# A transformer's group loop written out, with GpSimd's pieces halved and its copies replaced by rings of buffers

## The diff under test

The loop over the steps is written out on every engine, so that the group number is a constant everywhere. The turned context has a ring of three buffers, and each user reads the buffer of its group. There are two row buffers `RW`, taken in turn; ScalarE writes the normalised rows straight into them. GpSimd's masking of the keys and its scatter are each cut into two halves in different slots; `pairs` loses its products with the weights to a piece of its own (`weights_of`) two slots later; the bias sum `XB[0]` comes two slots later. The transposes that give the gates their input, and the work on the keys and the gates that shares their bank, change places. In the expert stage `tmp` now lies in a part of `km`, which is free there.

```diff
-        CT = sb("CT", [P, GROUP, P])
-        CTk = [sb(f"CTk{i}", [P, GROUP, P]) for i in range(2)]
+        CT = [sb(f"CT{i}", [P, GROUP, P]) for i in range(3)]
...
-        RW = sb("RW", [P, GROUP, WIDE])
+        RW = [sb(f"RW{i}", [P, GROUP, WIDE]) for i in range(2)]
...
-        tmp = [sb(f"tmp{i}", [P, 2, P]) for i in range(2)]
+        tmp = [km[1][:, 3, 2 * i:2 * i + 2, :] for i in range(2)]
...
-        def cycles(eng, cycle):
-
-            for t in range(-1, 3):
-                cycle(groups(t))
-            with eng.Fori(3, NG - 1) as t:
-                cycle(Groups(t, t + 1, t - 1, t, t - 2, t - 3))
-            for t in range(NG - 1, NG + 3):
+        def cycles(cycle):
+
+            for t in range(-1, NG + 3):
                 cycle(groups(t))
...
+            def weights_of(d_):
+
+                gp.wait_ge(rt, at(d_, "rt", 3))
                 W = wgt[1][:, :, 0:E1]
...
+            def scatter(d_, half):
+
+                row = RW[d_ % 2]
+                if half == 0:
+                    gp.wait_ge(red_s, at(d_, "red_s", 2))
+                    if d_ >= 2:
+                        gp.wait_ge(sc_d, at(d_ - 1, "sc_d", 0))
+                    nc.gpsimd.tensor_tensor(row[:, :, 2 * P:2 * P + 2], red[:, 0:2, :].rearrange("p q b -> p b q"),
+                                            onesf[:, 0:2 * GROUP].rearrange("p (b q) -> p b q", q=2),
+                                            ALU.mult).then_inc(rt, 1)
+                    nc.gpsimd.tensor_tensor(idrow[:], idrow[:], step512[:], ALU.add).then_inc(rt, 1)
+                    gp.wait_ge(rt, at(d_, "rt", 12))
+                    nc.gpsimd.tensor_tensor(row[:, :, 2 * P + 2:2 * P + 3],
+                                            idrow[:].rearrange("p (b o) -> p b o", o=1),
+                                            onesf[:, 0:GROUP].rearrange("p (b o) -> p b o", o=1),
+                                            ALU.mult).then_inc(row_id, 1)
+                    gp.wait_ge(row_id, at(d_, "row_id", 1))
+                    gp.wait_ge(b2_s, at(d_, "b2_s", 1))
+                    nc.gpsimd.tensor_tensor(rows_done[:], onet[:], onet[:], ALU.mult)
+                for b in (2 * half, 2 * half + 1):
                     nc.gpsimd.indirect_dma_start(
                         sorted_rows[:, :], bass.IndirectOffsetOnAxis(ap=dest[:, b:b + 1], axis=0),
-                        RW[:, b, :], None, bounds_check=DUMMY - 1, oob_is_err=False).then_inc(sc_d, 16)
...
+            def mask_keys(w, nk, done, ready, g, name, many, half):
+
+                for b in (2 * half, 2 * half + 1):
...
                     if a is not None and k == 0:
                         rstd_of(a, 0)
-                    if a is not None and k == 2:
+                    if e is not None and k == 3:
+                        pairs(e)
+                    if a is not None and k == 4:
                         gp.wait_ge(x_in, at(a, "x_in", 16))
                         add_bias(0, xb0_s)
-                    if e is not None and k == 3:
-                        pairs(e)
                     if c is not None and k == 5:
                         gp.wait_ge(xa_new, at(c, "xa_new", GROUP))
                         if x is not None:
                             gp.wait_ge(x_new, tail(0, x, GROUP - 1) + 1)
                         add_bias(1, xb1_s)
-                    if c is not None and k == 6:
-                        mask_keys(0, TOK, k_s, ke_s, c, "ke_s", True)
+                    if e is not None and k == 5:
+                        weights_of(e)
+                    if c is not None and k in (7, 9):
+                        mask_keys(0, TOK, k_s, ke_s, c, "ke_s", True, int(k == 9))
                     if a is not None and k == 7:
                         rstd_of(a, 1)
                     if e is not None and k == 8:
                         places(e)
-                    if e is not None and k == 13:
-                        scatter(e)
                     if x is not None and k == 11:
                         gp.wait_ge(mzs, at(x, "mzs", 1))
                         if d_ is not None:
...
                         nc.gpsimd.tensor_tensor(mbig[:, :, 0:KEYS], mz[:],
                                                 bigt[:].rearrange("p (o k) -> p o k", o=1)
                                                 .broadcast_to([P, GROUP, KEYS]), ALU.mult).then_inc(mb_s, 1)
-                    if x is not None and k == 12:
-                        mask_keys(1, KEYS, kc_s, kce_s, x, "kce_s", False)
                     if x is not None and k == 13:
                         gp.wait_ge(x_new, tail(0, x, GROUP - 1) + 1)
                         if d_ is not None:
                             gp.wait_ge(x_new, tail(1, d_, GROUP - 1) + 1)
                         add_bias(2, xb2_s)
-                    if k == 14:
-                        copies(x, c, a)
-                    if d_ is not None and k == 15:
-                        gp.wait_ge(lb_n, tail(1, d_, GROUP - 1) + 1)
-                        gp.wait_ge(sc_d, at(d_, "sc_d", 0))
-                        nc.gpsimd.tensor_tensor(RW[:, :, 0:P], xn[3][:], onet[:].rearrange("p (o c) -> p o c", o=1)
-                                                .broadcast_to([P, GROUP, P]), ALU.mult).then_inc(rx_s, 1)
+                    if e is not None and k in (11, 13):
+                        scatter(e, int(k == 13))
+                    if x is not None and k in (12, 14):
+                        mask_keys(1, KEYS, kc_s, kce_s, x, "kce_s", False, int(k == 14))
...
-                if w == 1 and b == 0:
-                    act.wait_ge(rx_s, at(g, "rx_s", 0))
-                nc.scalar.activation(xn[k][:, b, :], X[k][:, b, :], ACT.Identity, bias=shift[w][:, b:b + 1],
+                if w == 1 and b == 0 and g >= 2:
+                    act.wait_ge(sc_d, at(g - 1, "sc_d", 0))
+                out = xn[2][:, b, :] if w == 0 else RW[g % 2][:, b, 0:P]
+                nc.scalar.activation(out, X[k][:, b, :], ACT.Identity, bias=shift[w][:, b:b + 1],
...
                 if a is not None and k == 0:
                     act.wait_ge(ctp, at(a, "ctp", 1))
-                    if not (isinstance(a, int) and a == 0):
-                        act.wait_ge(ctk_s, at(a - 1, "ctk_s", 1))
-                    nc.scalar.activation(CT[:, :, 0:KEYS], four(psA)[:, :, 0:KEYS], ACT.Copy).then_inc(cts, 1)
+                    nc.scalar.activation(CT[a % 3][:, :, 0:KEYS], four(psA)[:, :, 0:KEYS], ACT.Copy).then_inc(cts, 1)
...
                     dve.wait_ge(b2_p, at(e, "b2_p", 1))
-                    dve.wait_ge(sc_d, at(e, "sc_d", 0))
-                    nc.vector.tensor_tensor(RW[:, :, P:2 * P], four(psA), X[3][:], ALU.add).then_inc(b2_s, 1)
+                    if e >= 2:
+                        dve.wait_ge(sc_d, at(e - 1, "sc_d", 0))
+                    nc.vector.tensor_tensor(RW[e % 2][:, :, P:2 * P], four(psA), X[3][:], ALU.add).then_inc(b2_s, 1)
...
                     dve.wait_ge(red_s, at(e, "red_s", 1))
+                    if e > 0:
+                        dve.wait_ge(sc_d, at(e, "sc_d", 0))
                     nc.vector.tensor_copy(dest[:], red[:, 2, :]).then_inc(red_s, 1)
...
+                    mm(psA[:, :], xb_w[:, 0, :], XQ[:].rearrange("p b t -> p (b t)")).then_inc(qc_p, 1)
+                if x is not None and k == 10:
+                    pe.wait_ge(qc_s, at(x, "qc_s", 1))
                     if a is not None:
                         pe.wait_ge(xts, at(a, "xts", 1))
-                    mm(psA[:, :], xb_w[:, 0, :], XQ[:].rearrange("p b t -> p (b t)")).then_inc(qc_p, 1)
-                if a is not None and k == 10:
-                    pe.wait_ge(xts, at(a, "xts", 1))
-                    if x is not None:
-                        pe.wait_ge(qc_s, at(x, "qc_s", 1))
-                    mm(psA[:, 0:GROUP], ff_g1[:], pooled[:]).then_inc(g1_p, 1)
+                    mm(four(psA)[:, :, 0:KEYS], xb_w[:, 1, :], CT[x % 3][:, :, 0:KEYS]).then_inc(kc_p, 1)
                 if a is not None and k == 11:
-                    if x is not None:
-                        pe.wait_ge(kce_s, at(x, "kce_s", 1))
                     pe.wait_ge(g1r_s, at(a, "g1r_s", 1))
                     for b in range(GROUP):
...
-                if a is not None and k == 8:
+                if a is not None and k == 9:
                     if x is not None:
-                        pe.wait_ge(xqs, at(x, "xqs", 1))
+                        pe.wait_ge(qc_s, at(x, "qc_s", 1))
                     elif c is not None:
                         pe.wait_ge(v_s, at(c, "v_s", 2))
                     for b in range(GROUP):
                         pe.wait_ge(ln_n, at(a, "ln_n", GROUP + b + 1))
                         last = nc.tensor.transpose(psA[:, b * P:(b + 1) * P], xn[1][:, b, :], ident[:])
                     last.then_inc(xtp, 1)
-                if x is not None and k == 10:
-                    pe.wait_ge(qc_s, at(x, "qc_s", 1))
-                    if a is not None:
```

(8 more changed lines are left out.)

## The computation

```python
x = x + xattn0(ln(x), ctx)        # one head: softmax(q k^T) v, Wo
x = x + ffn0(ln(x))               # per sequence: top 2 of 4 gates mix Wq, Wk, Wv; 16 heads of 8; Wo
x = x + xattn1(ln(x), ctx, mask)  # 16 heads of 8, masked scores -60000
x = x + moe(ln(x))                # per token: top 2 of 8 experts, hidden 256, gelu
```

## Where the time went without the edit

| what | before |
|---|---|
| time, median of 3 runs (lowest, highest) | 1788.76 us (1784.91, 1800.54) |
| profiled execution: time, span | 1782.5 us, 1780.7 us |
| busy, share of the span: PE, DVE, ACT, POOL | 85%, 67%, 63%, 42% |
| mean granted clock of TensorE, share of full speed | 0.917 |
| TensorE busy, 0 to 100 us (loads, first group) | 43.70 us |
| TensorE busy, 600 to 850 us (steps of the loop) | 225.85 us |
| TensorE busy, 1480 to 1781 us (experts) | 238.26 us |

### Profiler output for the unedited kernel

One profiled execution on the slowest core, in us unless ns is written; L12 is line 12 of the kernel. 1 busy time (PEld: TensorE's weight loads), 2 busy tenths in 40 slices (PEclk: granted clock), 3 DMA queues, 4 the chain that ended last, 5 costly groups with the idle time before them and its releaser, 6 DMA issues.

```text
span 1780.7 us, 38503 instructions
## 1 busy us (share of the span) xinstructions
PE 1514.7 (85%) x11835; PEld 1029.6 (58%) x11835; DVE 1191.3 (67%) x3397; ACT 1114.0 (63%) x2975; POOL 749.0 (42%) x1249
## 2 busy tenths in 40 slices
PE   3487999989889899899998989899989883399998
PEld 2354565655555555556555655565656542299997
DVE  1464779788787888887777788878787753033333
ACT  1254677867777777767776767676768751155554
POOL 2213334445454444444444344545445334045555
PEclk9996899989999998989898999998989975699999
DMA  2000000000000000000000000000000001677774
GB/s 78 9 10 15 6 13 7 22 9 24 6 24 12 18 12 23 7 24 6 24 6 24 6 24 6 24 12 13 6 13 25 2 13 59 229 243 241 228 231 134
DMA packets 65767, 83.87 MB, mean 47 GB/s; under 512 B 18250, under 2 KB 35334, under 8 KB 65632
## 3 DMA queue, kind: packets, MB, share of 16 engines
q1 hardware_dynamic: 58720, 69.69, 12.3%
q0 software_dynamic: 6912, 12.75, 2.0%
HBM read 61.95 MB, written 24.10 MB: 48 GB/s over the span
## 4 chain that ended last, share of the span: by engine, by line
issue 37%; PE 27%; POOL 23%; DVE 5%; SPq 3%; ACT 2%; POOLq 1%; DMA 1%; DVEq 0%; ACTq 0%
PE psS L1241 13%; PE psA L1241 7%; POOL km L654 4%; POOL rstd L570 3%; PE psT L1483 3%; POOL XB L579 3%; POOL sorted_rows L629 2%; POOL minus L566 2%; POOL ve L567 1%; POOL prod L606 1%; PE psO L1241 1%; POOL seen L601 1%; PE psX L1241 1%; DVE nm L1089 1%; POOL rstd L559 1%
## 5 line engine op out<-in xcount | busy, mean ns | idle before, releaser
L1089 DVE TENSOR_REDUCE nm<-psS 128x4 f32<-128x512 f32 (+1 forms) x512 | 341.6, 667 | 138.8 <-PE psS L1241 107.9
L771 ACT ACTIVATE pt<-psT 128x1024 f32<-128x1024 f32 (+1 forms) x256 | 263.0, 1027 | 260.6 <-PE psT L1483 260.6
L1241 PE MATMUL psS<-km,qg 32*128 32x512 f32 (+1 forms) x1024 | 308.6, 680 | 2.7 <-DVE sd L1094 2.4
L1483 PE MATMUL psT<-ident,pr 128*128 128x128 f32 (+1 forms) x2048 | 293.7, 291 | 0.0
L784 ACT ACTIVATE pr<-psS,nm 128x128 f32<-128x128 f32 (+1 forms) x1024 | 290.9, 384 | 0.0
L1483 PEld LDWEIGHTS psT<-ident,pr 128*128 128x128 f32 (+1 forms) x2048 | 255.7, 150 | 11.9 <-issue 10.4
L566 POOL TENSOR_TENSOR minus<-zerot,mv 128x1 f32<-128x1 f32 x128 | 37.0, 289 | 421.1 <-DVE mv L954 421.1
L780 ACT ACTIVATE pr<-sd 128x512 f32<-128x512 f32 (+1 forms) x256 | 160.1, 626 | 60.2 <-DVE sd L1094 60.2
L714 POOL DMA_INDIRECT out_x<-res,where x120 | 116.5, 971 | 160.8 <-DVE res L1233 113.1
L1094 DVE TENSOR_TENSOR sd<-psS,nm 128x512 f32<-128x512 f32 (+1 forms) x256 | 172.6, 674 | 9.9
L654 POOL TENSOR_TENSOR km<-kev,rmask 128x512 f32<-128x512 f32 (+1 forms) x128 | 126.3, 1019 | 125.2 <-ACT kev L823 122.2
(11 more groups left out here) (227 smaller groups left out, 2808.0 us busy)
## 6 DMA issues: line engine op xcount, KB each, us to landing
we<-in_experts SPq DMA_DIRECT2D x120, 257.0 KB, 3.2
rw<-sorted_rows SPq DMA_DIRECT2D x60, 260.0 KB, 2.7
sorted_rows<-empty SPq DMA_DIRECT2D x29, 260.0 KB, 2.3
X<-in_x SPq DMA_DIRECT2D x16, 256.0 KB, 2.7
ctx_in<-in_ctx SPq DMA_DIRECT2D x16, 240.0 KB, 2.9
msk_in<-in_mask SPq DMA_DIRECT2D x16, 240.0 KB, 2.5
out_x<-res,where POOLq DMA_INDIRECT x120
sorted_rows<-RW,dest POOLq DMA_INDIRECT x64, 2.5
```

The lines of the kernel that those rows point to most:

```text
L771: nc.scalar.activation(pt[n % 2][0:nk], psT[0:nk].rearrange("p a (h t) -> p (a h) t", t=P), ACT.Copy).then_inc(pt_s, 1)
L1089: nc.vector.tensor_reduce(m, src, AX_X, ALU.max, negate=True).then_inc(nm_s, 1)
L1241: return nc.tensor.matmul(out, lhsT, rhs, start=start, stop=stop, **kw)
L1483: last = nc.tensor.transpose(psT[0:nk, h // 4, (h % 4) * P:(h % 4 + 1) * P], pr[n % 2][:, h, 0:nk], ident[:])
```

## Forecast, written ahead of the run

The prediction took the loop over groups as bound by TensorE, about 90% busy, lengthened by short waits among in-order engines. Its terms, 25 + 15 + 12 + 8 + 14 = 74 us, led from 1,789 to 1,715 us, range 1,672 to 1,762.

## On the chip

The edit saved 6.9% of the run time.

The changed kernel takes 1671.68 us (median of 4 runs, 1666.29 to 1678.93), the kernel before 1794.65 us in the same comparison. The ratio is 0.931, with a 95% interval of 0.923 to 0.939: 123 us less.

A forecast was written before the change was run, and what follows sets the result against it.

The forecast's parts named there:

- the turn of the loop: VectorE's 2.59 us pause at each loop turn goes when the loop is written out: 31 us over twelve turns, 25 counted.
- XB: GpSimd's residual bias sum no longer comes late, as copies leave and the scatter is halved and earlier: 29.0 us waiting, 15 counted.
- the gates' turn: Turning the gates' input a step later gives the normalised rows a whole step: 15.3 us of waiting, 12 us counted.
- the second row buffer: Takes the wait for old scatters from the row sum, on which TensorE waits 12.5 us: 8 us counted.
- a higher clock: Stretches at TensorE's lower clock, some 13 us of an 84 us step, go with the gaps: 1 us a step, 14 us.
- The strongest way to the other side: Straight code fetched all along gives each step two 2.6 us pauses, other gains lost: about 1,820 us; chance of slower 0.05.

## Looking back

### Why the prediction was right in direction and too small

The prediction was 1,715 us, from five terms: 25 us for the turn of the loop, where VectorE paused; 15 for XB, the residual sum that GpSimd made late; 12 for the gates' turn, the transposes that give the gates their input, a step later in the slots; 8 for the second row buffer; and 14 for a higher clock. Measured were 1671.7 us, 123 us less than the kernel before beside it (1794.7) and not 74 us.

**Main cause of the gain.** At the end of every step of the kernel before stood two gaps: VectorE waited 2.3 us for the residual sum XB, which GpSimd made behind its scatter, and then 2.6 us at the turn of the loop. TensorE's clock was at its lower level there, for about 10 us. With the loop written out alone the kernel took 1777.3 us, with the sum ahead of the scatter alone 1783.4 us, with both 1723.2 us, against about 1800 us: 23, 17 and 75 us. One gap closed leaves the other, and the clock stays low (0.90 and 0.92 on average, 0.93 before); with both closed it is 0.97. These two edits bring 75 of the 123 us. It is the order of sum and scatter that closes the gap at XB, not the copies that leave GpSimd: with the copies gone, but the scatter whole and ahead of the sum again, the kernel took 1739.8 us and VectorE still waited 30.9 us for XB in 900 us.

**The step that failed** is the price of the clock, "an estimate of 1 us a step gives 14 us more" (twelve steps would make 12). For the same matmuls TensorE was busy 77.2 us a step before and 72.6 us after: 4.6 us a step, 55 us in twelve, and 53 us over the whole of the two profiled executions, which lie 113 us apart. The bound to size it by was there. The prediction had 13 us of a step at the lower of two levels, one half of the other, so up to 6.5 us a step could come back, and it counted 1 us. What came is near what the clocks measured afterwards say: 0.93 means some 12 us of a step of 86 us at the lower level, 0.98 means 3 us, and half of the difference is 4.5 us.

**Idle time.** The other four terms add up to 60 us. TensorE's idle time fell from 8.8 to 3.6 us a step, 62 us in twelve. That the sums agree is luck, for the parts are others, and they can't be added one by one:

- The pause at the loop's turn left as idle time, 2.5 us a step with the loop written out alone, but 1.6 us of it was taken back at once by the lower clock. More than half of the 2.5 us left at another place: TensorE's wait for the row sum, VectorE's sum into the row buffer, fell from 14.0 to 0.2 us in 900 us.
- XB, set at 15 us, is worth 17 us while the loop is there and 53 to 54 us once it is written out.
- The gates' turn, set at 12 us from TensorE's 1.3 us of waiting a step, has no single price. (The clock of 0.73 that the prediction names stands at this wait, in the middle of a step, where TensorE waited 1.20 us for the normalised rows.) On the kernel with the two gaps closed, but with the copies and whole pieces of before, it gave 22 us; TensorE's idle time stayed at 6.3 us a step there, since other waits grew, and its busy time fell by 1.0 us. Put back alone in the changed kernel it cost 47 us, at the same clock of 0.98, but there it also brought a small instruction of VectorE beside GpSimd's masking, which held it for 2.4 to 2.7 us in place of 0.2 us, and most of what TensorE then waited more for scores (27.8 instead of 10.0 us in 900 us) follows that instruction.
- The second row buffer, set at 8 us, is the other step that failed. The prediction let the row sum wait for old scatters. In the kernel before VectorE was never idle ahead of it (eleven sums from 350 to 1250 us). The sum follows the normalising `xn` at once, and that was slow because GpSimd made `XB[0]` beside it:

```profile
716.19 2.19 DVE L943 TENSOR_SCALAR xn<-X,mv,rstd 128x128 f32<-128x128 f32 x4
718.30 0.68 DVE L1034 TENSOR_TENSOR RW<-psA,X 128x512 f32<-128x512 f32 x1
...
716.26 1.27 POOL L579 TENSOR_TENSOR XB<-X,bo_a 128x512 f32<-128x512 f32 x1
```

With two row buffers, but `XB[0]` in its old slot, TensorE still waited 9.6 us in 900 us at this place; in the changed kernel, where `xn` takes 1.11 us, not at all. What the second buffer gives alone no run shows: with the ring of contexts, and without the halves, it gave 15 us.

**What the prediction did not have** is that GpSimd's long pieces stretch VectorE's instructions, and that TensorE waits behind some of them. Four products took 3.41 us beside the copies and 2.17 us without; with the copies gone TensorE's wait for VectorE's scores fell from 27.4 to 9.8 us in 900 us, and the kernel by 15 us. A division of VectorE with both operands in SBUF took 1.11 us while GpSimd masked the keys in one piece and 0.29 us in the changed kernel; with the halves in other slots TensorE's waits for it and at the row sum fell from 9.3 and 9.6 us to 0.5 and 0 us, and the kernel by another 15 us. TensorE's idle time fell by 1.2 and 1.5 us a step with the two, which is about what these waits make. The stretching is not gone, it is moved: in the changed kernel four products take 3.40 us beside `XB[0]`, and TensorE's wait for scores stays at 10.0 us. That the 30 us are all of this kind is read from the waits; no run changes the stretching alone.

**The strongest way to the other side**, that straight code brings pauses of its own to every step, did not come: the 29.0 us of pauses in eleven turns are gone, and nothing like them stands among VectorE's waits. More code was fetched (the page's instruction queue q8 moved 1.59 MB, and 0.64 MB before), but no pause came of it. The Trainium skill ("Runtime: NRT & Kernel Launch", section "Instruction fetch mechanics") says that instructions are fetched ahead in sequence and that a taken branch can force a fetch, which it gives as one reason why kernels prefer full unrolling. The trace agrees as far as the 2.6 us come only where the branch is; that they are a fetch no run here shows.

### What to carry to other kernels

Where TensorE's granted clock falls in each step, price the gain from its mean: the time at the lower level, halved, is the most that closing the gaps can give beside the gaps themselves (here 6 us a step, of which 4.6 came). Gaps that stand close together are to be closed together, since one left over keeps the clock low; a change that gains little alone can gain three times as much with its neighbour (17 and 54 us). And before a wait is put down to a buffer or a place in the slots, look at how long the instructions ahead of it took: a long piece on GpSimd is worth moving away from VectorE's instructions that TensorE waits for, and a piece that is moved can meet others in its new place.

### What the hardware showed that was not expected

- VectorE's `att<-osum,orec`, with both inputs in SBUF, takes 0.29 us in the changed kernel and 1.11 us beside GpSimd's whole masking; `att<-psX,orec`, of the same size with one input in PSUM, takes 291 ns on average in the kernel before and 292 ns in the changed one. The normalising `xn`, with one input tensor in SBUF, goes from 1.10 to 2.06 us for four. The Trainium skill ("GPSIMD Engine Reference", section "1. Specifications") says that GpSimd shares its SBUF interfaces with VectorE and contends with VectorE's instructions that have two SBUF inputs or run in a two-port mode; the trace agrees for the two inputs by these numbers, while no row here names the mode of `xn`.
- A VectorE instruction can be held through two of GpSimd's. The difference `ld<-lg,lmx` of 128x16 takes 0.17 us in the changed kernel. With the gates' turn put back, it or the comparison `eq` just ahead took 2.40 to 2.70 us in each of eleven steps, and ended within 0.1 us after the second of two pieces of GpSimd's masking.
- A low stretch of the clock needs no long gap. In the kernel with the loop written out alone it stood at the lower level from 870 to 882 us, and TensorE's waits there were 0.49 and 1.32 us. By these rows the gaps held it low, and what made it fall stays open: the clock was down shortly before 870 us already (0.85 from 866 to 870 us), ahead of the first of the two waits, and with the wait for XB gone as well it still fell at that place of a step, but was back after 3.4 us (0.62 and 0.95 in the two stretches of 4 us from 838 to 846 us). In the changed kernel with the gates' turn put back, waits of 1.27 us in the middle of the steps left the mean clock at 0.98.
